# Opening of a two-layer graph network: x loaded ahead of W, attention columns computed later, each quarter transposed and multiplied at once, W1·W2 last

**Profile.** One profiled execution on the slowest core, in us unless ns is written; L12 is line 12 of the kernel. 1 busy time (PEld: TensorE's weight loads), 2 busy tenths in 40 slices (PEclk: granted clock), 3 DMA queues, 4 the chain that ended last, 5 costly groups with the idle time before them and its releaser, 6 DMA issues.

```text
span 1113.1 us, 13028 instructions
## 1 busy us (share of the span) xinstructions
PE 971.5 (87%) x3847; PEld 647.6 (58%) x3847; DVE 929.5 (84%) x3097; ACT 652.6 (59%) x1356; POOL 142.1 (13%) x157
## 2 busy tenths in 40 slices
PE   2899999953999999999979968999968996999993
PEld 1777785633666766667656633446545563556662
DVE  4799995598888898989899039989999999999988
ACT  3556886272677686868752337329494766749210
POOL 0000001010121111211111000311110100121215
PEclk9899999985999999999989978999989998999996
DMA  9303321220111202101100001211201110110122
GB/s 317 144 2 150 151 77 75 77 76 0 39 39 39 76 1 76 39 39 39 39 29 10 1 1 38 76 38 39 76 1 38 39 39 1 38 41 37 39 85 76
DMA packets 14858, 62.16 MB, mean 56 GB/s; under 512 B 1984, under 2 KB 8384, under 8 KB 8384
## 3 DMA queue, kind: packets, MB, share of 16 engines
q1 hardware_dynamic: 14784, 61.30, 15.0%
HBM read 57.10 MB, written 4.19 MB: 55 GB/s over the span
## 4 chain that ended last, share of the span: by engine, by line
PE 42%; DVE 36%; ACT 16%; issue 4%; SPq 1%; DMA 1%; DVEq 0%; ACTq 0%
PE banks L966 24%; PE banks L1079 7%; DVE mbuf L1316 5%; DVE arena L1402 5%; ACT lifted L735 3%; ACT lifted L732 3%; DVE nmax L1288 3%; PE banks L985 3%; PE banks L999 3%; DVE arena L1193 3%; DVE mbuf L1396 3%; ACT arena L559 3%; PE banks L956 3%; DVE arena L1531 2%; DVE arena L1197 2%
## 5 line engine op out<-in xcount | busy, mean ns | idle before, releaser
L966 PE MATMUL banks<-arena 128*128 128x256 f32 (+1 forms) x1024 | 349.3, 492 | 8.9 <-ACT arena L559 8.9
L966 PEld LDWEIGHTS banks<-arena 128*128 128x128 f32 x1024 | 190.6, 192 | 126.0 <-issue 112.1
L966 PE MATMUL banks<-Xn,arena 128*128 128x256 f32 (+1 forms) x1024 | 240.9, 383 | 0.7 <-ACT arena L559 0.7
L966 PEld LDWEIGHTS banks<-Xn,arena 128*128 128x128 f32 x1024 | 189.3, 191 | 38.8 <-issue 14.5
L559 ACT ACTIVATE arena<-banks 128x512 f32<-128x512 f32 (+3 forms) x206 | 104.8, 529 | 139.4 <-PE banks L985 88.9
L544 POOL TENSOR_TENSOR Xb<-Xb,arena 128x256 f32<-128x256 f32 x96 | 98.7, 1029 | 598.1 <-ACT arena L559 506.1
L1288 DVE TENSOR_REDUCE nmax<-banks 128x1 f32<-128x2048 f32 x32 | 73.0, 2281 | 87.0 <-PE banks L999 87.0
L1402 DVE MAX8 arena<-mbuf 128x8 f32<-128x64 f32 x1024 | 136.0, 210 | 2.2
L822 ACT ACTIVATE arena<-banks,nmax 128x2048 f32<-128x2048 f32 x32 | 62.9, 1966 | 121.0 <-DVE nmax L1288 121.0
L1316 DVE SCALAR_TENSOR_TENSOR mbuf<-arena,th 128x2048 uint8<-128x2048 f32 x56 | 132.8, 2408 | 0.9
L1016 PE MATMUL banks<-arena 128*128 128x257 f32 x512 | 116.7, 388 | 9.7 <-DVE arena L1197 9.7
(11 more groups left out here) (180 smaller groups left out, 1009.9 us busy)
## 6 DMA issues: line engine op xcount, KB each, us to landing
arena<-in_adj SPq DMA_DIRECT2D x48, 1024.0 KB, 4.8
Xb<-in_x SPq DMA_DIRECT2D x4, 512.0 KB, 8.2
x_scratch<-Xb SPq DMA_DIRECT2D x1, 2048.0 KB, 6.3
arena<-x_scratch SPq DMA_DIRECT2D x1, 2048.0 KB, 9.5
out<-Xb SPq DMA_DIRECT2D x2, 896.0 KB, 4.1
U12s<-in_L_gnn_U SPq DMA_DIRECT2D x4, 256.0 KB, 10.2
U3s<-in_L_gnn_U SPq DMA_DIRECT2D x2, 256.0 KB, 9.3
arena<-in_L_gnn_W SPq DMA_DIRECT2D x1, 256.0 KB, 2.7
```

What stands on the lines that cost most here:

```text
L966: last = nc.tensor.matmul(pr[:, n % 2, 0:width], panel[:, j * P:(j + 1) * P], right[:, j, 0:width], start=j == 0, stop=j == NT - 1)
```

**Starting point.**

- time, median of 3: 1114.61 us (1114.42 to 1114.68)
- the profiled execution's own time: 1114.9 us
- its span: 1113.1 us
- granted TensorE clock, mean: 0.948
- TensorE busy: 971.5 us (87%)
- VectorE busy: 929.5 us (84%)
- ScalarE busy: 652.6 us (59%)
- first quarter's statistics begin: 9.23 us
- first normalisation begins: 16.18 us
- maximum that releases the attention loop: 43.75 us

**Reference program.**

```python
h = jnp.maximum(_layernorm(x, axis=-1), 0.0)
x = x + _L0_gnn_ref(h, adj, W, attn_l, attn_r)
h = jnp.maximum(_layernorm(x, axis=-1), 0.0)
x = x + _L1_gnn_ref(h, adj, W1, W2, W3, U1, U2, U3, gamma, beta)

def _L0_gnn_ref(feat, counting_attn, W, attn_l, attn_r):
    h = feat @ W
    a1 = h @ attn_l
    a2 = h @ attn_r
    a = jax.nn.leaky_relu(a1 + a2.T, ALPHA)
    a = a - jnp.max(a, axis=1, keepdims=True)
    nomi = jnp.exp(a) * counting_attn
    deno = jnp.sum(nomi, axis=1, keepdims=True)
    return jax.nn.elu(nomi / (deno + EPS) @ h)
...
# layer 1, twice: logits = Xa @ W1 @ W2 @ (Xa @ W3).T, softmax kept to its 0.9 nucleus,
# Xf, Xb, Xa = Rf @ Xf, Rb @ Xb, A @ Xa; Z += Xf @ U1 + Xb @ U2 + Xa @ U3; layer norm at the end
```

**Change tried.** The first two quarters of x are loaded ahead of W and the attention vectors, the other two behind them. VectorE computes the two attention columns behind the scales of the first quarter, on a semaphore of their own, which the first product waits for. ScalarE copies a quarter's transposes right behind its normalisation, and TensorE multiplies a quarter right behind its transposes; before, both did so one quarter later. VectorE copies the first quarter's products ahead of the third quarter's scales. W1 is transposed behind the second quarter's products, and W1·W2 is made behind the fourth quarter's transposes.

```diff
         @block.sync
         def _(sp):
+            sp.dma_start(Xb[:, 0:QT, :], rows(x)[:, 0:QT, :]).then_inc(x_in[0], 16)
+            sp.dma_start(Xb[:, QT:2 * QT, :], rows(x)[:, QT:2 * QT, :]).then_inc(x_in[1], 16)
             sp.dma_start(We[:, :, 0:D], rows(W)).then_inc(w0_in, 16)
...
-            for i in range(NQ):
+            for i in range(2, NQ):
                 part = slice(i * QT, (i + 1) * QT)
                 sp.dma_start(Xb[:, part, :], rows(x)[:, part, :]).then_inc(x_in[i], 16)
...
-            w1_turned()
             for n in range(NQ):
                 roots(n)
                 for t in range(*LN_PARTS[n]):
                     normalise(t, n)
-                if n:
-                    for q in (2 * n - 2, 2 * n - 1):
-                        flipped(TR_H + q, q)
-                else:
-                    w12()
-            for q in (2 * NQ - 2, 2 * NQ - 1):
-                flipped(TR_H + q, q)
+                if n == NQ - 1:
+                    w1_turned()
+                for q in (2 * n, 2 * n + 1):
+                    flipped(TR_H + q, q)
+            w12()
...
             def h2_rows(t):
                 n = PR_H2 + t
+                if t == 0:
+                    pe.wait_ge(columns_set, 2 * KD)
                 pe.wait_ge(tr_free, TR_H + t // 2 + 1)
...
-            pe.wait_ge(w2_in, 32)
-            for c in range(KD):
-                last = nc.tensor.transpose(pr[0:DA, 0, c * P:(c + 1) * P], W1s[:, c, :], ident[:])
-            last.then_inc(w1t_full, 1)
             for c in range(NQ):
                 for q in (2 * c, 2 * c + 1):
                     flip_rows(TR_H, 0, q)
-                if c == 0:
+                if c == NQ - 1:
                     pe.wait_ge(w1t_set, 1)
                     for i in range(KD):
                         last = nc.tensor.matmul(pr[:, 1, i * DA:(i + 1) * DA], W1T[:, i * P:(i + 1) * P], W2s,
                                                 start=True, stop=True)
                     last.then_inc(w12_full, 1)
-                if c:
-                    for t in range(*LN_PARTS[c - 1]):
-                        h2_rows(t)
-            for t in range(*LN_PARTS[NQ - 1]):
-                h2_rows(t)
+                for t in range(*LN_PARTS[c]):
+                    h2_rows(t)
+                if c == 1:
+                    pe.wait_ge(w2_in, 32)
+                    for i in range(KD):
+                        last = nc.tensor.transpose(pr[0:DA, 0, i * P:(i + 1) * P], W1s[:, i, :], ident[:])
+                    last.then_inc(w1t_full, 1)
...
-            dve.wait_ge(w0_in, 48)
-            for i in range(2):
-                for c in range(KD):
-                    link(nc.vector.scalar_tensor_tensor(out=wjunk, in0=We[:, c, 0:D], scalar=1.0,
-                                                        in1=albc[:, i, :], op0=ALU.mult, op1=ALU.mult,
-                                                        accum_out=We[:, c, D + i:D + i + 1]))
             for i, by in enumerate((1 - ALPHA, -(1 - ALPHA), -1.0, -ALPHA)):
                 filled = done.on(nc.vector.memset(shifts[:, i:i + 1], by))
+
+            def attention_columns():
+
+                dve.wait_ge(w0_in, 48)
+                for i in range(2):
+                    for c in range(KD):
+                        if i or c:
+                            dve.wait_ge(columns_set, 2 * i + c)
+                        nc.vector.scalar_tensor_tensor(out=wjunk, in0=We[:, c, 0:D], scalar=1.0, in1=albc[:, i, :],
+                                                       op0=ALU.mult, op1=ALU.mult,
+                                                       accum_out=We[:, c, D + i:D + i + 1]).then_inc(columns_set, 1)
...
                 if n < NQ:
                     stats(range(*LN_PARTS[n]), lambda t: dve.wait_ge(x_in[t // QT], 16))
                     variances(n)
+                if n == NQ - 1:
+                    for t in range(*LN_PARTS[0]):
+                        h2_copy(t)
                 if n:
                     scales(n - 1)
-            for n in range(NQ):
+                if n == 1:
+                    attention_columns()
+            for n in range(1, NQ):
                 for t in range(*LN_PARTS[n]):
                     h2_copy(t)
                 if n in (1, 2):
```

More of the change, by code:

```diff
@@ L386, in build @@
         w2_in = sem("w2_in")
+        columns_set = sem("columns_set")
         w1t_full, w1t_set, w12_full, w12_set = map(sem, "w1t_full w1t_set w12_full w12_set".split())
```

**Outcome.** Faster: a run takes 0.67% less time than it did.

| | before | after |
|---|---|---|
| time, median | 1114.64 us (6 runs) | 1107.01 us (6 runs) |
| ratio after to before | | 0.9933, 95% interval 0.9921 to 0.9946 |
| the profiled execution's own time | 1114.9 us | 1107.5 us |
| its span | 1113.1 us | 1105.7 us |
| granted TensorE clock, mean | 0.948 | 0.949 |

The account below looks back on a forecast made before the run. The opening was taken as one dependent chain until the maximum at 43.75 us, which releases the attention loop. Removing waits at its head puts the maximum near 36.3 us, 7.4 us saved: 1107.2 us, between 1104.6 and 1110.8.

Parts of the forecast that it names:

- The direction: Whole kernel: chances 0.90 faster, 0.07 same, 0.03 slower.
- the first normalisation: Opening, ScalarE: normalisation starts near 9.6 us, 6.6 us earlier, once x lands near 4.5 us.
- the fourth: Opening: the fourth quarter of x is normalised near 28 us, each quarter running serially in some 5.3 us.
- the attention vectors: Opening: they land later, about 10 us, and their products end near 12 us, before the first multiply wants them.
- the multiplies: End of the opening, TensorE: eight row tiles still to multiply, 7.1 us at full rate; maximum near 36.3 us, 7.4 us saved.
- more such gaps: Opening, TensorE: slow after idle time (1.94 us for eight transposes, about 0.9 when busy before); new order has more gaps.
- an earlier maximum should move the end by as much: After the opening: no later row waits for a fixed time, so the 7.4 us saved should move the end equally.
- The rival: Opening: TensorE slow throughout, 6.2 us per quarter, last two double their multiplies; maximum near 46 us, kernel 1117 us; slower given 0.03.

Follow-up runs that it names:

- the old lag: Kernel before with x loaded ahead and W1, W2 later, each quarter still copied and multiplied one quarter late: 1109.42 us; with the stretch near 190 us filled, 1106.78 us.
- the first of the two kept-warm kernels: Changed kernel plus 44 unused identity transposes ahead of the first quarter's transposes and 18 between the third quarter's transposes and products: 1108.11 us, ratio 0.9937.

**Why the prediction was right in its total and wrong in some of its steps.**

**The main cause.** The change took the wait for W1 and W2 off the head of TensorE and ScalarE and the wait for the attention vectors off the head of VectorE. Together they moved the first normalisation from 16.18 to 9.17 us and the maximum that releases the attention loop from 43.75 to 38.25 us, 5.5 us of the 7.4 us between the profiled spans. The two waits overlapped, so removing both gave more than the sum of the parts: with the early load of x alone the kernel took 1113.9 us (ratio 1.0002), since ScalarE still turned W1 first and the normalisation started at 17.08 us; with W1 and W2 later alone the maximum came 2.0 us earlier (and the kernel took 1109.9 us, ratio 0.9956); with both, but each quarter still copied and multiplied one quarter late, the maximum came at 38.66 us, that is 5.1 us earlier.

**Forecast and measured.** 1107.2 us was forecast and 1107.01 us measured. The direction, the first normalisation (9.6 us forecast, 9.17 us measured) and the fourth (end near 28 us against 28.8 us) held. The total is close by luck: two misses of about 1.9 us each, told below, cancel.

**A small miss: the attention vectors.** The forecast let them land at about 10 us and their products end near 12 us, before the first multiply wants them. They landed at 11.0 us, the products ended at 12.87 us, and the first multiply waited 0.50 us for them. The chain of waits of the changed opening begins with this load.

**The term that missed: the multiplies.** The forecast put the maximum at 36.3 us, 7.4 us earlier, with the last eight row tiles at the full rate of 7.1 us. They took 5.41 and 3.75 us, 2.0 us more in sum, since the third group of 16 multiplies ran at a granted clock of 0.51 behind 2.49 us of idle time; the first group took 5.82 us. The forecast said that the new order has more such gaps, but its sum has no price for them. With TensorE kept busy by transposes that nobody uses, the same four groups took 3.65 to 3.75 us and the maximum came at 35.10 us; the kernel then took 1103.0 us, ratio to before 0.9918 (0.9895 to 0.9941). (Of the 5.1 us between the profiled spans of this kernel and the changed one, 3.15 us are the opening.) So the half clock cost the changed opening about 3 us, and the dependences between the engines allow what had been forecast.

**Why the total came out all the same.** The opening was 1.9 us short of its forecast, and 1.9 us came from places that the forecast held fixed ("an earlier maximum should move the end by as much"). That step is wrong. In the profiled execution before, TensorE got half clock behind an idle stretch of 2.2 us near 190 us, and eight key products took 5.38 us; in that of after the same idle stretch was followed by 3.69 us for the same products. Filled with unused transposes, the stretch was followed by 3.69 us in the kernel before too, and the two filled kernels took 1112.66 and 1106.57 us, 6.1 us apart.

Whether the change has a part in this is open. In the profiles of kernels with the gap left idle, the products took 5.4 us in all three that kept one or both of the two waits, and 3.69 us in three of the four that had removed both; in the fourth of these they took 5.38 us. So the changed opening does not ensure the full clock there, but seven single profiles do not show that it is chance. The place is not the only one either: with W1 and W2 later alone, the kernel gained 2.3 us more than its opening, and its profile shows 1.5 us of that near 270 us, at transposes and products of which fewer ran at half pace.

The opening itself varies as well. Two executions of code that is the same up to that point reached the maximum at 43.75 and 45.27 us, and two with the changed opening at 38.25 and 38.86 us. The opening's gain is thus 4.9 to 7.0 us, depending on which two are compared. Of the 7.6 us between the medians, the two profiles show 5.5 us in the opening and 1.7 us near 190 us. How often each execution gets which clock at which place was not measured.

The Trainium skill, page "TensorE: Matmul & The Clock Gate", section "Part 1: The HAM clock gate (the "warmup" mystery)", says that one and the same kernel shows a different number of slow multiplies at its start from one run to the next. The traces here agree in kind, though each is of another kernel: 16 equal multiplies at the same place took 4.50 and 5.41 us in two kernels with the same opening.

**The order at once.** With the stretch near 190 us filled, copying and multiplying each quarter right behind its transposes gave nothing measurable: the old lag took 1106.78 us and the new order 1106.57 us. Without the fill the old lag took 1109.42 us (ratio 0.996) and the new order 1107.01 us (0.9933), while the maxima lay only 0.4 us apart. The 2.4 us between these two medians are not explained: the profiled execution of the old lag was the fastest of its five (1105.9 us, the others 1108.9 to 1110.4 us), and the slower ones left no trace. So the order at once is shown to be worth nothing in the opening's profile and in the filled kernels only. In the opening it makes the first products start at 12.9 us in place of 20.4 us, but it also makes VectorE's copies of the second quarter wait for the fourth scales, which leaves TensorE idle for 2.49 us ahead of the third group.

**The rival.** The case named for the other side, TensorE slow all through and the maximum near 46 us, did not come: two of four groups were slow, not all.

**What to carry to other kernels.**

When several loads hold the start of a chain, removing one of them may show nothing until the next is gone too: read for every engine what the first instruction of the chain waits for, and move all of them. Here multiplies behind an idle stretch of 2.2 to 2.5 us ran now at half clock (5.41 us for 16), now at full clock (3.69 us for eight key products in place of 5.38 us), so such a stretch should be priced at both levels and the gain forecast as a range. A difference of 1 to 2 us between two single profiles may sit in code that neither kernel changed; look where the lead between the two traces grows before crediting it to the change.

**What the runs showed of the hardware.**

Float32 transposes alone bring the full clock: in the kernel with 58 of them, 13 of them fall in the first 2.75 us and 47 in the next 5.10 us (two are counted in both), 0.21 and 0.11 us each (granted clock as the rows have it, which show 1.00 from the start, where the durations show half the rate):

```profile
1.85:4.60 2.75, 2.75 (x13) 2.75 (x14) 0.29 (x1) 0.15 (x1) 0.03 (x1) 1.00 1.00 318
4.60:9.70 5.10, 5.10 (x47) 4.89 (x45) 4.27 (x23) 0.93 (x4) 0.00 (x0) 1.00 0.83 162
```

In one trace the full clock outlasted 1.48 us of idle time and not a later 2.34 us: in the kernel with 44 transposes at first, the four real transposes behind 1.48 us without work took 0.66 us, and in the 2.34 us without work behind the next four, the granted clock fell to 0.50 and the 16 multiplies behind them took 6.35 us.

The time at which the two attention vectors land varied by more than a microsecond with nothing changed in the queue: 11.0 us in the changed kernel and 12.39 us in the first of the two kept-warm kernels, where it held the first products.
